# Mask products of the whole array, other makers of rows and key blocks, and new orders on four engines

## What was changed

- The mask rows of layer 0 lie in partitions 64 to 95 alone, and the mask product is a product of the whole array. Before, they lay twice (64 to 95, 96 to 127), and two tiles' mask products used two row groups, one after the other in program order. The two transfers of the mask carry half the bytes.
- The SM stage of layer 0 is one tile and no longer a pair, so it can stand in the order by itself.
- GpSimd normalises the second half of the first batch (LA:0:1), and VectorE makes the first key blocks (KR:0:0). Before it was the other way round. GpSimd makes the key blocks of a later batch b only after the halving (NM) of batch b - 1.
- The count of flags (F1, F2) uses bank TP, that of the ranks, and no longer S1.
- The orders of all four engines are new. In the middle the expert choice (RK, TT, RT) starts after three up products instead of six.

```diff
@@ ORDER, cut to the first batch, the middle and GpSimd
     "tensor": """
-        ID:4:10 LN:0:0 K:0:0 ID:6:3 Q:0:0 ID:6:2 LN:0:1 SM:0:0 Q:0:1 V:0:0 SM:1:0 LN:0:2 WR:0:0 Q:0:2 NT:0:0
...
-        PV:0:2 SM:1:3 OX:0:2 O:0:2 NT:0:3 S:0:3 SH:0:3 PR:2:0 ID:7:2 WQ:1:0 SU:0:3 PV:0:3 PR:3:0 UP0:0:0 UP0:1:0
-        OX:0:3 O:0:3 UP0:2:0 UP0:3:0 UP0:5:0 UP0:4:0 RK:0:0 TT:0:0 DN:0:0 DN:4:0 TT:0:1 UP0:6:0 RT:0:0 UP0:7:0
-        TT:0:2 UP0:8:0 UP0:9:0 TT:0:3 UP0:10:0 UP0:11:0 DN:2:0 F1:0:0 DN:5:0 K:1:0 DN:1:0 DN:3:0 KW:1:0 F2:0:0
-        DN:6:0 DN:7:0 Z:0:0 Z:1:0 XT2:0:0 ID:7:3 V:1:0 LN:2:0 XT2:0:1 SM:4:0 LN:2:1 ST:1:0 NT:1:0 SM:4:1 WR:2:0
...
+        ID:4:10 K:0:0 LN:0:0 ID:6:3 Q:0:0 ID:6:2 LN:0:1 SM:0:0 SM:1:0 Q:0:1 V:0:0 SM:2:0 LN:0:2 WR:0:0 SM:3:0
+        Q:0:2 NT:0:0 S:0:0 SH:0:0 WR:1:0 SM:0:1 SM:1:1 SU:0:0 PV:0:0 SM:3:1 SM:2:1 OX:0:0 LN:0:3 O:0:0 NT:0:1
...
+        PR:2:0 WQ:1:0 SU:0:3 PV:0:3 UP0:0:0 PR:3:0 OX:0:3 UP0:1:0 O:0:3 UP0:2:0 RK:0:0 UP0:3:0 TT:0:0 ID:7:3
+        RT:0:0 TT:0:1 DN:4:0 UP0:4:0 K:1:0 UP0:5:0 TT:0:2 UP0:6:0 UP0:7:0 KW:1:0 UP0:8:0 DN:5:0 TT:0:3 UP0:9:0
+        DN:6:0 F1:0:0 UP0:11:0 UP0:10:0 DN:2:0 DN:0:0 DN:3:0 F2:0:0 WR:2:0 DN:1:0 DN:7:0 Z:0:0 Z:1:0 V:1:0
...
     "scalar": """
-        RS:0:0 GT:0:0 XT:0:0 RS:0:1 QR:0:0 QT:0:0 XT:0:1 RS:0:2 QR:0:1 QT:0:1 XT:0:2 NT:0:0 QR:0:2 EX:0:0 EX:1:0
...
-        EX:1:3 EX:2:3 EX:3:3 PR:2:0 SU:0:3 PR:3:0 UP0:0:0 UP0:1:0 UP0:2:0 UP0:3:0 RS:1:3 RE:1:2 RK:0:0 TT:0:0
-        RE:3:3 UP0:4:0 UP0:5:0 TT:0:1 UP0:6:0 UP0:7:0 TT:0:2 UP0:8:0 UP0:9:0 TT:0:3 UP0:10:0 UP0:11:0 RT:0:0
...
+        RS:0:0 GT:0:0 RS:0:1 XT:0:0 QR:0:0 QT:0:0 RS:0:2 QR:0:1 XT:0:2 QR:0:2 NT:0:0 QT:0:2 EX:0:0 EX:1:0 EX:2:0
...
+        EX:3:3 PR:2:0 SU:0:3 PR:3:0 RE:1:2 UP0:0:0 UP0:1:0 RS:1:3 RK:0:0 TT:0:0 RE:3:3 UP0:2:0 TT:0:1 RT:0:0
+        UP0:3:0 UP0:4:0 UP0:5:0 TT:0:2 UP0:6:0 UP0:7:0 KW:1:0 UP0:8:0 TT:0:3 UP0:9:0 UP0:10:0 UP0:11:0 BD:1:0
...
     "vector": """
-        LS:0:0 SC:0:0 TH:0:0 LS:0:1 K:0:0 M0:0:0 LA:0:1 LS:0:2 SM:0:0 SM:1:0 SM:2:0 WR:0:0 SM:3:0 NM:0:0 LS:0:3
...
+        LS:0:0 SC:0:0 TH:0:0 LS:0:1 K:0:0 M0:0:0 KR:0:0 LS:0:2 XT:0:1 SM:0:0 SM:1:0 QT:0:1 SM:2:0 WR:0:0 M0:0:3
+        SM:3:0 NM:0:0 M0:0:1 V:0:0 LS:0:3 SM:0:1 WR:1:0 SM:1:1 LS:0:4 WG:0:0 SM:2:1 SM:3:1 NM:0:1 LS:1:0 R0:0:0
...
     "gpsimd": """
-        LA:0:0 CM:0:0 BO:0:0 C4:0:0 KR:0:0 KH:0:0 LA:0:2 WO:0:0 XB:0:0 KR:0:1 KR:0:2 LA:0:3 KR:0:3 XB:0:1 LA:0:4
-        WO:1:0 WD:0:0 XB:0:2 LA:1:0 PX:0:0 XB:0:3 PX:0:1 PX:0:3 PX:0:2 KH:1:0""",
+        LA:0:0 CM:0:0 C4:0:0 LA:0:1 KH:0:0 BO:0:0 LA:0:2 XB:0:0 WO:0:0 KR:0:1 XB:0:1 LA:0:3 WO:1:0 LA:0:4 KR:0:2
+        XB:0:2 LA:1:0 PX:0:0 WD:0:0 XB:0:3 KR:0:3 PX:0:1 PX:0:3 PX:0:2 KH:1:0""",
@@ the loads, block.sync
-            sp.dma_start(mask0[64:128, 0:S], mask_t0[:, 0:S]).then_inc(mask_in[0], 16)
+            sp.dma_start(mask0[64:96, 0:S], mask_t0[:, 0:S]).then_inc(mask_in[0], 16)
...
@@ GpSimd
                 elif name == "KR":
+                    if b:
+
+                        pool.wait_ge(nm_done, nm_at[(0, b - 1)] + 1)
                     key_rows(pool, b)
@@ TensorE, the part for layer 0
-            def scores_for_max(pair, b):
-
-                if pair == 0:
-                    pe.wait_ge(kr_done[b], 1)
...
-                parts = (2 * pair, 2 * pair + 1)
-                for part in parts:
-                    may_fill(pe, SM_BANKS[part % 2], "SM", b, part)
-                    at = 128 * near_tile(b, part)
-                    pe.matmul(bank[SM_BANKS[part % 2]][:], QR[:, at:at + 128], KR[:, b, :], start=True, stop=False,
-                              skip_group_check=True)
...
-                for i, part in enumerate(parts):
-                    r = slice(64 + 32 * i, 96 + 32 * i)
-                    fill(SM_BANKS[i])(pe.matmul(bank[SM_BANKS[i]][:], shift[0][r, b, 128 * part:128 * part + 128],
-                                                w16("mask_rows")[r, :], start=False, stop=True,
-                                                tile_position=(64 + 32 * i, 0), skip_group_check=True))
...
+            def scores_for_max(part, b):
+
+                if part < TB:
+                    k = SM_BANKS[part % 2]
+                    pe.wait_ge(qr_done[next(u for u in range(len(UNITS)) if UNITS[u][0] == b and
+                                            UNITS[u][1] <= part < UNITS[u][1] + UNITS[u][2])], 1)
+                    if part == 0:
+                        pe.wait_ge(kr_done[b], 1)
+                    at = 128 * near_tile(b, part)
+                    rows, masks, keys_of = QR[:, at:at + 128], shift[0][:, b, 128 * part:128 * part + 128], KR[:, b, :]
...
+                may_fill(pe, k, "SM", b, part)
+                pe.matmul(bank[k][:], rows, keys_of, start=True, stop=False)
+                if part in (0, TB):
+                    pe.wait_ge(mask_done[(0, b) if part < TB else (1, 0)], 1)
                     pe.wait_ge(w_in[MASKING], 16)
...
+                fill(k)(pe.matmul(bank[k][:], masks, w16("mask_rows"), start=False, stop=True))
@@ VectorE, the rows of the mask
-                r = slice(64, 96 if layer else 128)
-                source = mask1[r, :] if layer else mask0[r, S * b:S * b + S]
-                dve.tensor_scalar(shift[layer][r, b, :], source, 0.0, MASKED, ALU.is_equal, ALU.mult)\
+                source = mask1[64:96, :] if layer else mask0[64:96, S * b:S * b + S]
+                dve.tensor_scalar(shift[layer][64:96, b, :], source, 0.0, MASKED, ALU.is_equal, ALU.mult)\
                     .then_inc(mask_done[(layer, b)], 1)
```

More of the change, by code:

```diff
@@ L86 @@
     "tensor": """
-        ID:4:10 LN:0:0 K:0:0 ID:6:3 Q:0:0 ID:6:2 LN:0:1 SM:0:0 Q:0:1 V:0:0 SM:1:0 LN:0:2 WR:0:0 Q:0:2 NT:0:0
-        S:0:0 SH:0:0 SM:0:1 SU:0:0 PV:0:0 WR:1:0 SM:1:1 OX:0:0 LN:0:3 O:0:0 NT:0:1 S:0:1 SH:0:1 Q:0:3 LN:0:4
-        SU:0:1 SM:0:2 PV:0:1 PR:0:0 SM:1:2 OX:0:1 O:0:1 NT:0:2 S:0:2 SH:0:2 Q:0:4 LN:1:0 SU:0:2 SM:0:3 PR:1:0
-        PV:0:2 SM:1:3 OX:0:2 O:0:2 NT:0:3 S:0:3 SH:0:3 PR:2:0 ID:7:2 WQ:1:0 SU:0:3 PV:0:3 PR:3:0 UP0:0:0 UP0:1:0
-        OX:0:3 O:0:3 UP0:2:0 UP0:3:0 UP0:5:0 UP0:4:0 RK:0:0 TT:0:0 DN:0:0 DN:4:0 TT:0:1 UP0:6:0 RT:0:0 UP0:7:0
@@ L92 @@
-        TT:0:2 UP0:8:0 UP0:9:0 TT:0:3 UP0:10:0 UP0:11:0 DN:2:0 F1:0:0 DN:5:0 K:1:0 DN:1:0 DN:3:0 KW:1:0 F2:0:0
-        DN:6:0 DN:7:0 Z:0:0 Z:1:0 XT2:0:0 ID:7:3 V:1:0 LN:2:0 XT2:0:1 SM:4:0 LN:2:1 ST:1:0 NT:1:0 SM:4:1 WR:2:0
-        SH:1:0 ST:1:1 NT:1:1 RX:0:1 SH:1:1 WR:3:0 SU:1:0 PV:1:0 SU:1:1 PV:1:1 RX:0:0 O:1:0 O:1:1 ID:0:12 LN:3:0
-        UP1:0:0 TG:0:0 LN:3:1 UP1:1:0 SG:0:0 SG:1:0 UP1:2:0 UP1:3:0 SG:3:0 DN1:1:0 UP1:4:0 DN1:0:0 SG:2:0
-        DN1:4:0 UP1:0:1 TG:0:1 UP1:1:1 DN1:3:0 SG:0:1 DN1:2:0 UP1:2:1 SG:1:1 SG:2:1 UP1:3:1 UP1:4:1 DN1:0:1
@@ L97 @@
-        SG:3:1 DN1:1:1 DN1:2:1 DN1:3:1 DN1:4:1""",
-    "scalar": """
-        RS:0:0 GT:0:0 XT:0:0 RS:0:1 QR:0:0 QT:0:0 XT:0:1 RS:0:2 QR:0:1 QT:0:1 XT:0:2 NT:0:0 QR:0:2 EX:0:0 EX:1:0
-        EX:2:0 EX:3:0 QT:0:2 SU:0:0 RS:0:3 RS:0:4 XT:0:3 NT:0:1 RS:1:0 EX:0:1 EX:1:1 EX:2:1 EX:3:1 RE:0:0 QT:0:3
-        SU:0:1 PR:0:0 NT:0:2 RS:1:1 EX:0:2 EX:1:2 EX:2:2 EX:3:2 QT:0:4 SU:0:2 XT:1:0 PR:1:0 NT:0:3 RS:1:2 EX:0:3
-        EX:1:3 EX:2:3 EX:3:3 PR:2:0 SU:0:3 PR:3:0 UP0:0:0 UP0:1:0 UP0:2:0 UP0:3:0 RS:1:3 RE:1:2 RK:0:0 TT:0:0
-        RE:3:3 UP0:4:0 UP0:5:0 TT:0:1 UP0:6:0 UP0:7:0 TT:0:2 UP0:8:0 UP0:9:0 TT:0:3 UP0:10:0 UP0:11:0 RT:0:0
-        KW:1:0 BD:0:0 BD:1:0 RS:2:0 XT2:0:0 RS:2:1 XT:2:0 XT2:0:1 XT:2:1 NT:1:0 EX1:0:0 NT:1:1 EX1:0:1 SU:1:0
-        SU:1:1 RS:3:0 RS:3:1 GA:0:0 GA:0:1 XT:3:0 UP1:0:0 UP1:1:0 UP1:2:0 XT:3:1 UP1:4:0 UP1:3:0 UP1:0:1 UP1:1:1
-        UP1:2:1 UP1:3:1 GL:0:0 UP1:4:1""",
@@ L107 @@
-    "vector": """
-        LS:0:0 SC:0:0 TH:0:0 LS:0:1 K:0:0 M0:0:0 LA:0:1 LS:0:2 SM:0:0 SM:1:0 SM:2:0 WR:0:0 SM:3:0 NM:0:0 LS:0:3
[L109 to L115, removed]
+        ID:4:10 K:0:0 LN:0:0 ID:6:3 Q:0:0 ID:6:2 LN:0:1 SM:0:0 SM:1:0 Q:0:1 V:0:0 SM:2:0 LN:0:2 WR:0:0 SM:3:0
@@ new lines @@
+        Q:0:2 NT:0:0 S:0:0 SH:0:0 WR:1:0 SM:0:1 SM:1:1 SU:0:0 PV:0:0 SM:3:1 SM:2:1 OX:0:0 LN:0:3 O:0:0 NT:0:1
+        S:0:1 SH:0:1 LN:0:4 Q:0:3 SU:0:1 PV:0:1 SM:0:2 SM:1:2 LN:1:0 PR:0:0 SM:2:2 SM:3:2 OX:0:1 O:0:1 NT:0:2
+        S:0:2 SH:0:2 Q:0:4 SU:0:2 SM:0:3 SM:1:3 PR:1:0 PV:0:2 SM:3:3 SM:2:3 OX:0:2 O:0:2 NT:0:3 S:0:3 SH:0:3
+        PR:2:0 WQ:1:0 SU:0:3 PV:0:3 UP0:0:0 PR:3:0 OX:0:3 UP0:1:0 O:0:3 UP0:2:0 RK:0:0 UP0:3:0 TT:0:0 ID:7:3
+        RT:0:0 TT:0:1 DN:4:0 UP0:4:0 K:1:0 UP0:5:0 TT:0:2 UP0:6:0 UP0:7:0 KW:1:0 UP0:8:0 DN:5:0 TT:0:3 UP0:9:0
@@ new lines @@
+        DN:6:0 F1:0:0 UP0:11:0 UP0:10:0 DN:2:0 DN:0:0 DN:3:0 F2:0:0 WR:2:0 DN:1:0 DN:7:0 Z:0:0 Z:1:0 V:1:0
+        XT2:0:0 WR:3:0 LN:2:0 XT2:0:1 SM:4:0 LN:2:1 ST:1:0 NT:1:0 SM:4:1 SH:1:0 ST:1:1 NT:1:1 RX:0:0 SH:1:1
+        SU:1:0 PV:1:0 SU:1:1 RX:0:1 PV:1:1 O:1:0 O:1:1 ID:0:12 LN:3:0 LN:3:1 UP1:0:0 TG:0:0 UP1:1:0 SG:1:0
+        SG:0:0 UP1:2:0 UP1:3:0 SG:2:0 DN1:0:0 UP1:4:0 DN1:1:0 SG:3:0 UP1:0:1 TG:0:1 UP1:1:1 DN1:2:0 UP1:2:1
```

(90 more changed lines are left out.)

## The computation

```python
x = x + tanh(g_xattn[0]) * L0_xattn(layernorm(x), ctx, ctx, mask_if1)   # softmax over 32 keys, masked
x = x + tanh(g_ffn[0])   * L0_ffn(layernorm(x))
x = x + tanh(g_xattn[1]) * L1_xattn(ctx, layernorm(x), mask_ik0)
x = x + tanh(g_ffn[1])   * L1_ffn(layernorm(x))                         # 16 routed experts, top 4, 2 shared

# L0_ffn: each of 8 experts chooses its 256 best tokens of all 2048
Sm = softmax(xf @ Wr + br)
G, idx = top_k(Sm.T, n_tok // 8)
mid = silu(tokens @ W_up[group] + b_up)
out = mid @ W_down + b_down
y = zeros.at[idx].add(G * out)
```

## Baseline

| | before |
|---|---|
| time, median of 3 runs | 109.11 us (109.11 to 109.97) |
| the profiled execution's own time | 109.78 us |
| its span on the slowest core | 108.0 us (cores 106.4 to 108.0) |
| PE (TensorE) busy | 99.6 us, 92% |
| DVE (VectorE) busy | 73.8 us, 68% |
| ACT (ScalarE) busy | 58.6 us, 54% |
| POOL (GpSimd) busy | 26.0 us, 24% |
| DMA | 8.21 MB, nearly all in the first 32 us |
| chain that ended last, by engine | PE 77%, ACT 7%, DVE 6%, DMA 3%, issue 3%, POOL 2% |

### One profiled run, no edit

One profiled execution on the slowest core, in us unless ns is written; L12 is line 12 of the kernel. 1 busy time (PEld: TensorE's weight loads), 2 busy tenths in 40 slices (PEclk: granted clock), 3 DMA queues, 4 the chain that ended last, 5 costly groups with the idle time before them and its releaser, 6 DMA issues.

```text
span 108.0 us, 1965 instructions; the slowest of 8 cores (106.4 to 108.0 us)
## 1 busy us (share of the span) xinstructions
PE 99.6 (92%) x634; PEld 63.4 (59%) x634; DVE 73.8 (68%) x256; ACT 58.6 (54%) x139; POOL 26.0 (24%) x53
## 2 busy tenths in 40 slices
PE   5996966999999999999999699999999999899991
PEld 2252622236552754365658398887896876478890
DVE  3479699579679975877789285788677507756241
ACT  4224424574587248904887979900886355773220
POOL 6196693006999400000000042003000000000000
PEclk9999996699999999999999999999999999999999
DMA  2989999999900000000000000000000000000000
GB/s 66 237 199 274 206 334 335 387 333 238 314 34 0 0 0 0 9 0 0 0 0 0 6 0 3 0 0 0 0 0 6 0 0 0 0 6 0 0 24 27
DMA packets 3498, 8.21 MB, mean 76 GB/s; under 512 B 544, under 2 KB 1472, under 8 KB 3360
## 3 DMA queue, kind: packets, MB, share of 16 engines
q1 hardware_dynamic: 3488, 8.08, 26.3%
HBM read 7.95 MB, written 0.13 MB: 75 GB/s over the span
## 4 chain that ended last, share of the span: by engine, by line
PE 77%; ACT 7%; DVE 6%; DMA 3%; issue 3%; POOL 2%; POOLq 0%; DVEq 0%; ACTq 0%
PE bank L1023 10%; PE bank L840 5%; PE bank L887 5%; PE bank L1068 4%; PE bank L1095 4%; PE bank L849 4%; PE bank L796 4%; PE bank L1006 4%; PE bank L922 3%; PE bank L1040 3%; PE bank L911 3%; PE bank L898 3%; DMA X<-in_x0a 3%; PE bank L778 3%; PE bank L784 2%
## 5 line engine op out<-in xcount | busy, mean ns | idle before, releaser
L1223 DVE TENSOR_REDUCE mx<-bank 128x16 f32<-128x512 f32 x18 | 11.8, 686 | 5.1 <-PE bank L804 3.4
L1023 PE MATMUL bank<-wdn,MID 128*128 128x256 f32 (+1 forms) x48 | 11.3, 382 | 0.0
L1040 PE MATMUL bank<-idle 128*128 128x512 bf16 x32 | 10.1, 459 | 1.1 <-POOL idle L496 1.1
L1023 PEld LDWEIGHTS bank<-wdn,MID 128*128 128x128 f32 (+1 forms) x48 | 8.8, 190 | 1.3 <-issue 0.2
L606 ACT ACTIVATE PT<-bank 128x512 f32<-128x512 f32 x16 | 8.3, 604 | 2.2 <-PE bank L849 2.2
L597 ACT ACTIVATE shift<-bank 32x512 bf16<-32x512 bf16 (+1 forms) x6 | 2.9, 480 | 11.6 <-PE bank L828 11.6
L380 POOL TENSOR_SCALAR PX<-P 128x512 f32<-128x512 f32 x4 | 2.6, 654 | 27.2 <-DVE P L1290 27.1
L493 POOL TENSOR_SCALAR XN<-X,less_mean,rstd 128x128 f32<-128x128 f32 x16 | 7.0, 447 | 7.8 <-issue 6.7
L1305 DVE SCALAR_TENSOR_TENSOR beats<-PRW,P,W 128x256 bf16<-128x256 f32 x16 | 6.7, 478 | 0.7 <-ACT PRW L680 0.7
L1006 PE MATMUL bank<-XT,wup 128*128 128x256 f32 (+1 forms) x24 | 6.4, 386 | 0.6 <-ACT MID L628 0.6
L887 PE MATMUL bank<-PT,W 128*32 128x512 f32 (+1 forms) x48 | 6.7, 497 | 0.0
(11 more groups left out here) (193 smaller groups left out, 216.8 us busy)
## 6 DMA issues: line engine op xcount, KB each, us to landing
XBT<-in_x_t SPq DMA_DIRECT2D x4, 256.0 KB, 9.8
wdn<-in_w_down SPq DMA_DIRECT2D x1, 1024.0 KB, 14.5
W<-in_w SPq DMA_DIRECT2D x1, 848.0 KB, 10.7
X<-in_x SPq DMA_DIRECT2D x3, 256.0 KB, 9.0
wup<-in_w_up SPq DMA_DIRECT2D x1, 682.0 KB, 10.1
wdn<-in_w_dn SPq DMA_DIRECT2D x1, 576.0 KB, 16.4
wup<-in_w_up SPq DMA_DIRECT2D x1, 576.0 KB, 17.3
TAB<-in_mask_t SPq DMA_DIRECT2D x1, 384.0 KB, 9.1
```

Source lines behind the costliest of these rows:

```text
L1023: ins = pe.matmul(bank[k][:, 2 * D * (g % 2):2 * D * (g % 2) + 2 * D], MID[0:rows_in, NF * g + f, 128 * j:128 * j + 128], wdn[0:rows_in, f ...
L1040: pe.matmul(bank[k][:], idle[:, 0:128], idle[:], start=True, stop=True)
L1223: dve.tensor_reduce(mx[:, at, :], bank[k][:].rearrange("p (h k) -> p h k", h=H), AX_X, ALU.max)\
```

## On the chip

The edit saved 1.0% of the run time.

The changed kernel takes 108.39 us (median of 4 runs, 108.13 to 108.42) against 109.49 us for the kernel before (109.11 to 109.97); the ratio is 0.9899 with a 95% interval of 0.9862 to 0.9936. The forecast of 106.0 us stood for a gain of 3.1 us, nearly three times this one.

What follows compares the result with a forecast made beforehand. TensorE, busy 92% of the span, was taken as the bound. 109.1 - 1.0 (start) - 1.7 (halving) - 0.95 (clock) + 1.3 (masks) - 0.8 (middle) = 105.95, so 106.0 us, between 104.2 and 108.3 us.

Steps and rivals of the forecast that it cites:

- The halving: First halving of the maxima on VectorE, slowed beside GpSimd's key blocks; holding later key blocks back gains 1.7 us.
- The start: First 20 us: normalisations given to GpSimd and first tiles' scores begun before the second unit is turned gain 1.0 us.
- Its way to a slower kernel: Transfers hold the start through the fourth block's mask rows; masks still cost 1.3 us, giving 110.4 us; slower 0.09.
- Between the first two batches: The chain was read as running through TensorE almost without a break from about 20 to 59 us; no gain counted.
- The clock: First eight score products, 2.02 us after TensorE's wait and 1.07 us later; with the wait gone, 0.95 us comes back.
- The mask products: Eight pairs as whole-array products, 0.48 instead of 0.32 us each, cost 1.3 us more, all on TensorE's chain.
- The middle: Expert choice ahead of up products, with two idle products fewer, gains 0.8 us; an estimate with little behind it.
- two idle products fewer: Part of the middle's 0.8 us gain, counted together with the expert choice ahead of up products.

Runs made afterwards that it cites:

- four further kernels with the changed start: Changed kernel with old middle and end (105.94 us), old orders behind the projection (107.11 us), PR:3:0 ahead of the first up product (108.13 us), or XT:0:0 earlier (108.78 us).
- the eight kernels: The kernel before (109.49 us), the changed kernel (108.39 us), its four variants, and the kernel before with masks alone (109.68 us) or one GpSimd wait (108.16 us).

## Review

### Why the prediction missed

The forecast was 106.0 us, a gain of 3.1 us; the kernel took 108.39 us, a gain of 1.1 us. The main cause is the new order in the middle, which the forecast had put down as a gain of 0.8 us: it made the stretch from the fourth batch's score products to the end of layer 0's sums 2.3 us longer (33.62 against 31.30 us, median of the cores). With only the orders of middle and end put back, the changed kernel took 105.94 us, and the stretch 31.30 us. That this is close to 106.0 us is chance, since the forecast's terms for the middle and for the masks were both wrong.

- **The halving, 1.7 us expected: right in mechanism.** VectorE's first halving of the maxima ran beside GpSimd's key blocks and took 1.94 us; with those key blocks behind it, it takes 0.24 us. From its beginning to the first score products the cores take 0.69 us in the changed kernel and 2.41 us before (1.10 us with the one wait alone). With nothing but the second batch's key blocks held behind that halving, the kernel before took 108.16 us against 109.67 us. The Trainium skill, in SBUF — State Buffer, Who interferes with whom, says that a VectorE instruction with two inputs in SBUF contends with a GpSimd instruction that reads SBUF, and calls the ports that they share an exclusive lock; the trace agrees, as the halving's 1.94 us end 0.1 us behind the end of GpSimd's 2.05 us (16.93 and 16.82 us).
- **The start, 1.0 us expected: not won.** The forecast gave the second unit's normalisations to GpSimd and counted 1.0 us for it and for earlier scores. The first halving begins at 14.70 us before and at 14.99 us after; in four further kernels with the changed start it was 14.39 to 14.58 us. So up to there the start was between 0.3 us later and 0.3 us earlier. On core 1 GpSimd begins these normalisations at 8.31 us and is done at 9.73 us; VectorE before was at them from 7.63 to 9.60 us. And VectorE now has a mask's rows (0.54 us) between the last two reductions. With ScalarE's first read-out put ahead, the first score products started at 15.27 us, within the 15.08 to 15.68 us of the kernels with the changed start, so as far as this one execution shows, that read-out doesn't hold the start. The forecast also said that the scores of the first tiles now start before the second unit is turned; both orders have them right behind that turning (LN:0:1). Its way to a slower kernel, a start held by the second mask transfer, didn't come about: on core 1 the transfer had landed at 12.3 us, and the mask's rows began at 13.78 us. In both kernels core 1's chain begins with the landing of the first weights (5.28 and 5.68 us). The first score products start 1.43 us earlier in all (17.11 to 15.68 us), hardly more than the 1.28 us of the one wait alone; in the quickest of the further kernels it was 2.0 us.
- **Between the first two batches, nothing expected: 0.75 us won.** The forecast read the chain as almost unbroken on TensorE from 20 to 59 us. It was not: from 23.4 to 27.1 us it went through ScalarE's inverse sums, then the deviations of the second batch's rows, then GpSimd's normalisations. From the first to the second batch's score products the cores take 9.20 us after, and took 9.95 us before where the clock didn't fall. With the masks alone the 9.95 us stayed. In the new order of ScalarE those deviations stand ahead of the sums. That this is the reason was read from the traces and not tried alone.
- **The clock, 0.95 us expected: right for two cores of eight.** While TensorE waited for the long halving, the granted clock of cores 3 and 5 fell (0.66 on core 3 between 15 and 20 us), and they took 11.1 us from the first to the second batch's score products, the others 9.95 us. The other six cores had no fall to win back. With the second key blocks held behind the halving no core fell under 0.998, so the fall came with that wait. It isn't the only way to it: in one execution of the changed kernel with the old orders behind the projection one core fell too (0.984), though its halving took 0.23 us. In 20 further executions of the kernel before, one to four cores had such a fall; in the four of the changed kernel none had. Since the metric is the slowest core, this is still most of what was measured: the median core ends 0.3 us earlier, the slowest 1.3 us.
- **The mask products, 1.3 us of cost expected: wrong.** The price of the products was nearly right, 0.45 against 0.32 us for a pair (0.48 forecast), but it was summed without what stands behind them. With the whole-array masks alone the kernel took 109.68 us, beside 109.67 us before. The raw tiles, products of the whole array, took 1.16 us behind the row groups and 1.02 us behind whole-array masks: they pay what the row groups saved. Where attention products follow (0.99 us in both) nothing is paid back, and in the fourth batch more than the 0.13 us is.
- **The middle, 0.8 us of gain expected: the step that failed.** The forecast called this an estimate with little behind it, and counted two idle products fewer as won. They had filled a wait for the exponentials: in the chain the sums behind them took 1.09 us before and 1.52 us after, longer by just the 0.43 us of the idle products. The new order brings the first turned probabilities 3.3 us forward and the last ones by nothing. It does so by putting products that need ScalarE's answer right behind the product that asks for it. Ahead of the projection's end this cost 0.9 us: TensorE waits 0.78 us for ScalarE to read out a bank, ahead of the raw tiles. Moving the one turning that fills this bank ahead of an up product won 0.5 us in the stretch, and a wait of 0.3 us stayed; the old order has two up products there. Behind the projection, where three up products instead of six precede the choice, TensorE has only 1.03 us of ready down products to run while ScalarE loads a table (1.28 us), where the old order had 2.76 us; it runs three idle products and waits 0.38 us. With the old orders behind the projection alone the kernel took 107.11 us and the stretch 32.21 us, so this part cost 1.4 us. The trace has 0.65 us of idle products and 0.22 us of router weights in this part that the old order had behind it; how the 1.4 us divide among these, waits and the rest was not tried. Those stages (router weights, idle products) won nothing where they left: from the end of the sums to the end the cores take 25.01 us, against 25.13 before.

The two errors partly hid each other: 1.3 us too much cost for the masks, and 3.1 us too much hope for the middle (0.8 expected, 2.3 lost). The start's missing 1.0 us was nearly made up by the 0.75 us that the forecast had put at nothing.

### What to carry to other kernels

Where TensorE is busy 92% of the span, a reorder is priced by what TensorE has ready to run at each hand-over to another engine; bringing the start of a dependent chain forward wins nothing if its last link stays where it is and the ready work that covered the hand-overs is used up. Price a cheaper or dearer product together with the product behind it, by the chain's sum over both. And a short VectorE instruction that shows a longest time seven times its median (1.93 against 0.26 us) is worth a look at what GpSimd ran beside it: one wait that moved GpSimd's work won 1.5 us here.

### What the runs showed of the hardware

- Two mask products in two row groups took 0.32 us, in the whole array 0.45 us, yet with raw tiles of the whole array behind them the sum was the same (1.16 us behind the one, 1.02 behind the other), with attention products behind them it was not (0.99 us in both), and over all eight pairs the kernel's time was the same (ratio 0.9972, 0.9931 to 1.0012).
- ScalarE's table load took 1.28 us in each of the eight kernels. It began within 0.02 us of the end of the instruction before, and the next one began 0.02 us behind it (60.47 us, behind a load from 59.17 us); of the five loads behind the program's start, on cores 0 and 1 of all eight kernels, four were followed within 0.06 us and one within 0.8 us. The Trainium skill, in ScalarE: Activation LUTs, What ACT_TABLE_LOAD costs, adds a drain of about 1.38 us to each load; no gap of that size stands there, so the measured 1.28 us decides here.
- In the kernel before, TensorE waited 1.23 to 1.26 us for the first halving on each of the eight cores, and two of them alone then lost clock: core 3's granted clock was 0.66 as a mean from 15 to 20 us, a mixture of 1.2 and 2.4 GHz, and core 1's was 1.00.
